# Adding the causal mask to a score tile's diagonal block: a TensorE matmul replaced by a VectorE addition

## The chip, the cores and the metric

The kernel runs on one NeuronCore of one Trainium2 chip. The metric is the device time of one execution in microseconds (us); lower is better. TensorE is called PE, its weight loads PEld, VectorE DVE, ScalarE ACT, GpSimd POOL.

## What is computed

Four sequences of 512 tokens, 256 features wide, go through six blocks, each adding to the residual stream x: a mixture of experts, latent attention (mla), the mixture of experts again, a gated feed-forward block with 2:4 sparsity, rotary attention (mha), and the feed-forward block again. The part of the reference that the change is about stands in both attention blocks, with 16 heads each (cut from the latent one):

```python
scores = jnp.einsum('bhqd,bhkd->bhqk', q_full, k_full) * scale
causal = jnp.triu(jnp.ones((s, s), dtype=bool), k=1)
scores = jnp.where(causal, -jnp.inf, scores)
```

A softmax over the keys and the product with the values follow, and then an output projection that is summed over the heads.

## The kernel before

Six blocks run one after the other: moe0, mla, moe1, ffn0, mha, ffn1. Everything is float32; a product is made of three float32r matmuls (`mm3`, lines 58 to 60: high by high, high by low, low by high), so most operands exist as a rounded high part, written by ACT, and a remainder, written by DVE.

Both attention blocks hold their softmax in the class `Core`. One step handles one head of one sequence, 64 steps in all (4 sequences of 16 heads). Each engine has its own written-out program for a step; the engines meet only through semaphores, and no scheduler moves anything. For each head:

- PE makes the scores of four row blocks of 128 queries, i = 0 to 3, block i against the first (i + 1) * 128 keys, in three parts (`PARTS`: block 3, then blocks 2 and 0, then block 1) into two PSUM banks (`pe_scores`, line 955). After the three matmuls of a block comes a fourth, line 961: the identity times the matrix `causal` (0 on and below the diagonal, -2^100 above), accumulated onto the last 128 columns of the block.
- DVE takes the negated row maximum of each block straight out of PSUM (`dve_max`, line 968), ACT the exponential and its row sum (`act_exp`, line 977), DVE the reciprocal and the scaling (`dve_norm`, lines 984 and 988).
- PE transposes the probabilities in three groups (`pe_turn`, line 1001), ACT copies each group out as the high part (`act_pT`, line 1009), DVE writes the remainder (`dve_pT`, line 1015), PE multiplies with the values (`pe_values`, line 1025), ACT and DVE split that result (lines 1034 or 1036, and `dve_oT_stacked` at 1048 or `dve_oT` at 1070), and PE adds its output projection into two banks (`pe_project_stacked`, line 1058, in mla; `pe_project`, through `mm3`, in mha).

The steps overlap: while a step n ends, the scores of head n + 1 are made. The order of a step on DVE in mla (line 1520) is: remainder of group 0 and of group 1 for head n; maxima of part 0 for head n + 1; remainder of group 2; maxima of part 1; normalisation of part 0; maxima of part 2; normalisation of part 1; remainder of head n's result (1048); normalisation of part 2; remainder of the queries of head n + 2 (1463). On PE (line 1318) it is: transposes of group 1, scores of part 0 for n + 1, transposes of group 2, scores of part 1, values, scores of part 2, transposes of a later query, projection of a later query, transposes of group 0 for n + 1, output projection of head n. The output projection waits for the remainder of the result (line 1054).

In mha a step has more work on PE: `project` (line 1703) makes queries, keys and values of head n + 3, 24 wide matmuls and four bias matmuls (line 1715). DVE also applies the sine half of the rotation (line 1876) and splits keys and queries (1880, 1883).

The matrix `causal` and the identity are made once by POOL in `setup`, in float32, and DVE copies both into float32r for the matmul (lines 289 and 290).

Of the kernel before, what the change touches and what calls it, by code (L numbers as in the profile page):

```python
# [14 lines left out]
F32R = mybir.dt.float32r  # L15
BF16 = mybir.dt.bfloat16
ALU = mybir.AluOpType
# [3 lines left out]
P = 128  # L21
# [34 lines left out]
def mm3(pe, out, w, x, start, stop):  # L56

    pe.matmul(out, w[0], x[0], start=start, stop=False, skip_group_check=True)  # L58
    pe.matmul(out, w[0], x[1], start=False, stop=False, skip_group_check=True)  # L59
    return pe.matmul(out, w[1], x[0], start=False, stop=stop, skip_group_check=True)  # L60
# [6 lines left out]
class Weights:  # L67
# [3 lines left out]
    def __init__(self, nc, name, ahead, place):  # L71

        self.nc, self.name, self.ahead = nc, name, ahead
        self.come = nc.alloc_semaphore(name + "_ahead")
        self.loads = {}
        self.end = nc.sbuf_usable_end // 32 * 32
        self.size = self.size_ahead = nc.sbuf_usable_end - self.end
        place(self)

    def sb(self, part, n, shape):  # L80


        self.end -= 4 * int(np.prod(shape[1:]))
        self.size = self.nc.sbuf_usable_end - self.end
        if part in self.ahead:
            self.size_ahead = self.size
        return self.nc.alloc_sbuf_tensor_at(f"{self.name}_nat_{n}", shape, F32, offset=self.end)
# [172 lines left out]
def setup(nc, c, x_in, weights):  # L260

    with ExitStack() as ctx:
        loaded = nc.alloc_semaphore("x_loaded")
        made = nc.alloc_semaphore("constants_made")
        shaped = nc.alloc_semaphore("constants_shaped")
        with nc.Block() as block:
            @block.sync
            def _(sp):
                sp.dma_start(c.x[:], x_in.rearrange("b (t p) d -> p (b t) d", p=P)).then_inc(loaded, 16)
                weights.load_ahead(sp)  # L270
                sp.wait_ge(loaded, 16)

            @block.gpsimd
            def _(pool):
                pool.memset(c.minus_half[:], -0.5).then_inc(made, 1)
                pool.memset(c.ident[:], 0.0).then_inc(made, 1)
                pool.memset(c.causal[:], 0.0).then_inc(made, 1)
                pool.memset(c.ones2[:], 1.0).then_inc(made, 1)
                pool.wait_ge(made, 4)
                pool.affine_select(out=c.ident[:], in_=c.ident[:], compare_op=ALU.not_equal, fill=1.0, base=0,  # L280
                                   pattern=[[-1, P]], channel_multiplier=1).then_inc(shaped, 1)

                pool.affine_select(out=c.causal[:], in_=c.causal[:], compare_op=ALU.is_ge, fill=MASKED, base=0,
                                   pattern=[[-1, P]], channel_multiplier=1).then_inc(shaped, 1)

            @block.vector
            def _(dve):
                dve.wait_ge(shaped, 2)
                dve.tensor_copy(c.ident_r[:], c.ident[:])
                dve.tensor_copy(c.causal_r[:], c.causal[:])  # L290
                dve.tensor_copy(c.ones2_r[:], c.ones2[:])


# [330 lines left out]
def ffn_weights(w):  # L624
    def place(self):
        self.up = {m: self.sb(m, m, [P, KD, FI]) for m in "gu"}
        self.down = self.sb("d", "d", [P, GB, 4 * D])
        for m, source in zip("gu", ("w_gate", "w_up")):
            self.loads[m] = [(self.up[m][:], w[source].rearrange("(k p) f -> p k f", p=P))]
        self.loads["d"] = [(self.down[:], w["w_down"].rearrange("(q p j) d -> p q (j d)", q=GB, j=4))]  # L630
    return place
# [290 lines left out]
class Core:  # L922
# [7 lines left out]
    def __init__(self, nc, ctx, name, c, rows, values, kT, qT, turn_bank):  # L930
        sb = lambda n, s, d=F32: ctx.enter_context(nc.sbuf_tensor(f"{name}_{n}", s, d))
        sem = lambda n: nc.alloc_semaphore(f"{name}_{n}")
        self.c, self.values, self.kT, self.qT, self.rows = c, values, kT, qT, rows
        self.y_bank, self.score_bank, self.turn_bank = c.bank[6:8], c.bank[0:2], turn_bank
        self.o_bank = c.bank[5]
        self.neg_max, self.sum, self.inv = sb("neg_max", [P, TB]), sb("sum", [P, TB]), sb("inv", [P, TB])
        self.p = sb("p", [P, ROWS])
        self.pT = [sb("pT_hi", [P, ROWS], F32R), sb("pT_lo", [P, ROWS], F32R)]

        place = nc.sbuf_base  # L940
        sb("oT_place", [P, S])
        self.oT_whole = nc.alloc_sbuf_tensor_at(name + "_oT_whole", [rows, S], F32, offset=place)
        self.oT = [nc.alloc_sbuf_tensor_at(name + "_oT_hi", [rows, S], F32R, offset=place), sb("oT_lo", [rows, S], F32R)]
        self.scored, self.max, self.exp, self.inverted = sem("scored"), sem("max"), sem("exp"), sem("inverted")
        self.normed, self.turned, self.pT_act, self.pT_dve = sem("normed"), sem("p_turned"), sem("pT_act"), sem("pT_dve")
        self.oT_again = sem("oT_again")
        self.summed, self.oT_act, self.oT_dve, self.y_done = sem("o_summed"), sem("oT_act"), sem("oT_dve"), sem("y_done")


# [5 lines left out]
    def pe_scores(self, pe, n, part):  # L955
        if part == 2:
            pe.wait_ge(self.exp, n * 3 + 1)
        for i in self.PARTS[part]:
            out = self.score(i)
            mm3(pe, out, [x[:, i * P:(i + 1) * P] for x in self.qT], [x[:, 0:(i + 1) * P] for x in self.kT], True, False)  # L960
            last = pe.matmul(out[:, i * P:(i + 1) * P], self.c.ident_r[:], self.c.causal_r[:], start=False, stop=True,  # L961
                             skip_group_check=True)
        last.then_inc(self.scored, 1)

    def dve_max(self, dve, n, part):
        dve.wait_ge(self.scored, n * 3 + part + 1)
        for i in self.PARTS[part]:
            last = dve.tensor_reduce(self.neg_max[:, i:i + 1], self.score(i), AX_X, ALU.max, negate=True)  # L968
        last.then_inc(self.max, 1)
# [972 lines left out]
def finish(nc, c, out):  # L1942
    stored = nc.alloc_semaphore("stored")
    with nc.Block() as block:
        @block.sync
        def _(sp):
            sp.dma_start(out.rearrange("b (t p) d -> p (b t) d", p=P), c.x[:]).then_inc(stored, 16)
            sp.wait_ge(stored, 16)


def program(nc, a, out, blocks=6, only=None):
    with ExitStack() as ctx:
        sb = lambda n, s, d=F32: ctx.enter_context(nc.sbuf_tensor(n, s, d))
        c = Common()
        c.x = sb("x", [P, NT, D])
        c.bank = [ctx.enter_context(nc.psum_tensor(f"bank{i}", [P, 512], F32)) for i in range(8)]
        c.minus_half = sb("minus_half", [P, 2 * TB])
        c.ident, c.ident_r = sb("ident", [P, P]), sb("ident_r", [P, P], F32R)
        c.causal, c.causal_r = sb("causal", [P, P]), sb("causal_r", [P, P], F32R)
        c.ones2, c.ones2_r = sb("ones2", [2, P]), sb("ones2_r", [2, P], F32R)  # L1960
        l0 = {k[len("L0_ffn_"):]: v for k, v in a.items() if k.startswith("L0_ffn_")}
        l1 = {k[len("L1_ffn_"):]: v for k, v in a.items() if k.startswith("L1_ffn_")}
        l0_attn, l1_attn = ({k[len("L0_attn_"):]: v for k, v in a.items() if k.startswith(l + "_attn_")} for l in ("L0", "L1"))

        todo = [(moe, "moe0", l0, moe_weights(l0), "g"), (mla, "mla", a, mla_weights(l0_attn), "xqo"),
                (moe, "moe1", l0, moe_weights(l0), "g"), (ffn, "ffn0", l1, ffn_weights(l1), "gud"),
                (mha, "mha", a, mha_weights(l1_attn), "qk"), (ffn, "ffn1", l1, ffn_weights(l1), "")]
        todo = todo[:blocks] if only is None else [todo[i] for i in only]
        weights = [Weights(nc, name, ahead, place) for _, name, _, place, ahead in todo] + [Weights(nc, "none", "", lambda self: None)]
        setup(nc, c, a["L0_attn_hidden_states"], weights[0])  # L1970
        for i, (block, name, arrays, _, _) in enumerate(todo):
            with nc.cleanup_on_exit():
                block(nc, c, name, arrays, weights[i], weights[i + 1])
        finish(nc, c, out)
# [33 lines left out]
```

## Time and profile before

| | |
|---|---|
| device time, median of 3 runs | 2596.07 us (2591.99 to 2596.5) |
| profiled execution, first to last instruction (span) | 2588.4 us |
| PE busy / PEld busy | 2362.7 us (91%) / 2077.6 us (80%) |
| DVE busy | 1765.3 us (68%) |
| ACT busy / POOL busy | 1268.2 us (49%) / 817.4 us (32%) |
| line 961: matmuls | 512 |
| line 968: row maxima | 512 |

The span is counted within the profiled execution, from its first to its last instruction; for that execution the profile gives no other time. The median of the runs shown is 7.7 us above it. Shares are averages over six blocks with different limits, so that the two attention blocks have to be read by themselves, in windows of the span: mla's heads lie at about 400 to 930 us, mha's at about 1490 to 2385 us. In a timeline, a row tells start, duration, engine, line, operation, output and inputs, shape and count; what stands in square brackets is the idle time of the engine ahead of it and what ended it.

### The profile page before, as it was taken

The page shows a single profiled execution, that of the slowest core. Times are in us where ns is not written, and L with a number is a line of the kernel's source. Part 1 is how long each engine was busy: PE and PEld are TensorE (multiplying, and loading weights), DVE is VectorE, ACT ScalarE, POOL GpSimd, SP SyncE. Part 2 cuts the span into 40 slices and gives each one's busy share as a digit, 9 for nine tenths or more (in the row PEclk, how much of TensorE's full clock was granted, in tenths as well). Part 3 has the DMA queues.
Part 4 walks back from the last instruction along what each step waited for, and adds up shares of the span by engine and source line. Part 5 has one row for each costly group of instructions (what it writes and reads, how often), then busy time and mean ns, then how long its engine had stood idle before and what let it go on. Part 6 is the DMA issues. An engine that isn't in the chain of part 4 may idle for free. (4 is left out here: it accounts for less than half of the span.)

```text
span 2588.4 us, 42995 instructions
## 1 busy us (share of the span) xinstructions
PE 2362.7 (91%) x14510; PEld 2077.6 (80%) x14510; DVE 1765.3 (68%) x3691; ACT 1268.2 (49%) x2924; POOL 817.4 (32%) x1047
## 2 busy tenths in 40 slices
PE   6999979999999969999597699999999999998696
PEld 5888768888998968888486588888888887887485
DVE  5455446888887874554686677767767776776785
ACT  3233246767676742322342455555555555554442
POOL 2000013222222310000135355545545554553244
PEclk8999888999998979999799899999999999999798
DMA  7000010000000030000200200000000000000100
GB/s 215 1 1 0 5 55 11 0 11 0 10 0 1 0 105 1 1 0 1 65 1 1 75 1 0 0 1 0 0 0 1 0 0 0 1 0 8 42 1 33
DMA packets 40112, 41.77 MB, mean 16 GB/s; under 512 B 11010, under 2 KB 37396, under 8 KB 39444
## 3 DMA queue, kind: packets, MB, share of 16 engines
q1 hardware_dynamic: 40020, 40.60, 5.2%
q8 instruction: 51, 0.84, 0.1%
q14 instruction: 41, 0.34, 0.0%
HBM read 34.83 MB, written 2.10 MB: 14 GB/s over the span
## 5 line engine op out<-in xcount | busy, mean ns | idle before, releaser
L1876 DVE TENSOR_TENSOR mha_part<-mha_raw,mha_sin 128x256 f32<-128x256 f32 x256 | 158.6, 622 | 143.3 <-ACT mha_raw L1799 143.3
L1799 ACT ACTIVATE mha_raw<-bank 128x384 f32<-128x384 f32 x256 | 125.5, 491 | 239.2 <-PE bank L1715 176.7
L525 ACT ACTIVATE moe_silu<-bank 128x512 f32<-128x512 f32 x112 | 67.1, 599 | 342.4 <-PE bank L60 342.4
L553 DVE TENSOR_TENSOR moe_h<-moe_silu,bank 128x512 f32<-128x512 f32 x112 | 77.0, 687 | 219.9 <-ACT moe_silu L525 219.3
L1855 POOL TENSOR_TENSOR mha_raw<-mha_raw,mha_cos 128x256 f32<-128x256 f32 x256 | 190.1, 742 | 103.8 <-DVE mha_part L1876 103.8
L1857 POOL TENSOR_TENSOR mha_raw<-mha_raw,mha_part 128x256 f32<-128x256 f32 x256 | 199.0, 777 | 20.1
L58 PE MATMUL bank<-mha_wqkv_hi,mha_xT_hi 128*128 (+1 forms) x512 | 195.2, 381 | 2.3 <-DVE mha_xT_lo L254 1.6
L1860 POOL TENSOR_TENSOR mha_v_lo<-mha_raw,mha_v_hi 128x512 fp32r<-128x512 f32 x64 | 82.3, 1286 | 317.7 <-ACT mha_v_hi L1804 317.7
L60 PE MATMUL bank<-mha_wqkv_hi,mha_xT_lo 128*128 (+1 forms) x512 | 173.7, 339 | 0.0
L59 PE MATMUL bank<-mha_wqkv_lo,mha_xT_hi 128*128 (+1 forms) x512 | 173.3, 339 | 0.0
L1442 POOL TENSOR_TENSOR mla_q_sin<-mla_q,mla_sin 128x128 f32<-128x128 f32 x128 | 56.1, 459 | 360.1 <-ACT mla_q L1370 360.1
L815 POOL TENSOR_TENSOR ffn_h_lo<-ffn_h,ffn_h_hi 128x512 fp32r<-128x512 f32 x64 | 96.6, 1541 | 211.9 <-ACT ffn_h_hi L776 211.9
L1015 DVE TENSOR_TENSOR mla_core_pT_lo<-bank,mla_core_pT_hi 128x384 fp32r<-128x384 f32 (+1 forms) x192 | 114.8, 599 | 67.2 <-ACT mla_core_pT_hi L1009 67.1
L977 ACT ACTIVATE mla_core_p<-bank,mla_core_neg_max 128x512 f32<-128x512 f32 (+3 forms) x256 | 134.2, 527 | 50.5 <-DVE mla_core_neg_max L968 50.4
L977 ACT ACTIVATE mha_core_p<-bank,mha_core_neg_max 128x512 f32<-128x512 f32 (+3 forms) x256 | 134.8, 532 | 48.5 <-DVE mha_core_neg_max L968 48.5
L968 DVE TENSOR_REDUCE mha_core_neg_max<-bank 128x1 f32<-128x512 f32 (+3 forms) x256 | 117.8, 480 | 47.2 <-PE bank L961 47.1
L1009 ACT ACTIVATE mla_core_pT_hi<-bank 128x384 fp32r<-128x384 f32 (+1 forms) x192 | 100.6, 525 | 100.4 <-PE bank L1001 100.3
L988 DVE TENSOR_SCALAR mha_core_p<-mha_core_p,mha_core_inv 128x512 f32<-128x512 f32 (+3 forms) x256 | 135.7, 550 | 6.8
L968 DVE TENSOR_REDUCE mla_core_neg_max<-bank 128x1 f32<-128x512 f32 (+3 forms) x256 | 118.6, 484 | 22.4 <-PE bank L961 22.1
L58 PE MATMUL bank<-moe_d_hi,moe_h_hi 128*128 128x256 f32 x448 | 127.6, 285 | 4.3 <-DVE moe_h_lo L563 4.3
L60 PE MATMUL bank<-moe_d_hi,moe_h_lo 128*128 128x256 f32 x448 | 125.3, 280 | 0.0
L59 PE MATMUL bank<-moe_d_lo,moe_h_hi 128*128 128x256 f32 x448 | 125.3, 280 | 0.0
(338 smaller groups left out, 8194.3 us busy)
## 6 DMA issues: line engine op xcount, KB each, us to landing
moe_nat_g<-in_L_ffn_exp_wg SPq DMA_DIRECT2D x2, 1408.0 KB, 11.5
moe_nat_u<-in_L_ffn_exp_wu SPq DMA_DIRECT2D x2, 1408.0 KB, 7.3
moe_nat_d<-in_L_ffn_exp_wd SPq DMA_DIRECT2D x4, 704.0 KB, 8.3
mla_batch<-mla_down SPq DMA_DIRECT2D x4, 640.0 KB, 3.2
x<-in_L_attn_hidden_states SPq DMA_DIRECT2D x1, 2048.0 KB, 8.3
mla_nat_o<-in_L_attn_w_o SPq DMA_DIRECT2D x1, 2048.0 KB, 9.8
ffn_nat_g<-in_L_ffn_w_gate SPq DMA_DIRECT2D x2, 1024.0 KB, 5.0
ffn_nat_u<-in_L_ffn_w_up SPq DMA_DIRECT2D x2, 1024.0 KB, 7.1
```

Source lines behind the costliest of these rows:

```text
L58: pe.matmul(out, w[0], x[0], start=start, stop=False, skip_group_check=True)
L59: pe.matmul(out, w[0], x[1], start=False, stop=False, skip_group_check=True)
L60: return pe.matmul(out, w[1], x[0], start=False, stop=stop, skip_group_check=True)
L968: last = dve.tensor_reduce(self.neg_max[:, i:i + 1], self.score(i), AX_X, ALU.max, negate=True)
L977: last = act.activation(self.row(i), self.score(i), ACT.Exp, bias=self.neg_max[:, i:i + 1], scale=1.0, accum_out=self.sum[:, i:i + 1])
L988: last = dve.tensor_scalar(self.row(i), self.row(i), self.inv[:, i:i + 1], None, ALU.mult)
L1009: act.activation(self.pT[0][:, col:col + width], self.turn_bank[part][:, 0:width], ACT.Copy).then_inc(self.pT_act, 1)
L1015: dve.tensor_tensor(self.pT[1][:, col:col + width], self.turn_bank[part][:, 0:width], self.pT[0][:, col:col + width].bitcast(F32), ALU.sub ...
L1799: act.activation(raw[:, t, :], t_bank[t][:, 0:W3], ACT.Copy).then_inc(s_raw, 1)
L1855: pool.tensor_tensor(mine, mine, cos[:, t, :].unsqueeze(1).broadcast_to([P, 2, DK]), ALU.mult).then_inc(s_cos, 1)
L1857: pool.tensor_tensor(raw[:, t, 0:QK], raw[:, t, 0:QK], part[:, t, :], ALU.add).then_inc(s_qk, 1)
L1876: dve.tensor_tensor(four(part[:, t, :]), four(raw[:, t, 0:QK])[:, :, ::-1, :], table, ALU.mult).then_inc(s_sin, 1)
```

## The change

Line 961 goes: the third matmul of `mm3` now closes the accumulation of a block. In `dve_max`, DVE adds the float32 matrix `causal` to the diagonal 128 x 128 block of each score tile, reading and writing PSUM in place, then signals a new semaphore, `masked`, and waits for it itself before the row maxima of that part. The two float32r copies in `setup` go, and so do their buffers.

```diff
@@ setup
                 dve.wait_ge(shaped, 2)
-                dve.tensor_copy(c.ident_r[:], c.ident[:])
-                dve.tensor_copy(c.causal_r[:], c.causal[:])
                 dve.tensor_copy(c.ones2_r[:], c.ones2[:])
@@ Core.__init__
-        self.oT_again = sem("oT_again")
+        self.oT_again, self.masked = sem("oT_again"), sem("masked")
@@ Core.pe_scores
         for i in self.PARTS[part]:
             out = self.score(i)
-            mm3(pe, out, [x[:, i * P:(i + 1) * P] for x in self.qT], [x[:, 0:(i + 1) * P] for x in self.kT], True, False)
-            last = pe.matmul(out[:, i * P:(i + 1) * P], self.c.ident_r[:], self.c.causal_r[:], start=False, stop=True,
-                             skip_group_check=True)
+            last = mm3(pe, out, [x[:, i * P:(i + 1) * P] for x in self.qT], [x[:, 0:(i + 1) * P] for x in self.kT], True, True)
         last.then_inc(self.scored, 1)
 
     def dve_max(self, dve, n, part):
         dve.wait_ge(self.scored, n * 3 + part + 1)
+        for i in self.PARTS[part]:
+            diagonal = self.score(i)[:, i * P:(i + 1) * P]
+            last = dve.tensor_tensor(diagonal, diagonal, self.c.causal[:], ALU.add)
+        last.then_inc(self.masked, 1)
+        dve.wait_ge(self.masked, n * 3 + part + 1)
         for i in self.PARTS[part]:
             last = dve.tensor_reduce(self.neg_max[:, i:i + 1], self.score(i), AX_X, ALU.max, negate=True)
         last.then_inc(self.max, 1)
@@ program
-        c.ident, c.ident_r = sb("ident", [P, P]), sb("ident_r", [P, P], F32R)
-        c.causal, c.causal_r = sb("causal", [P, P]), sb("causal_r", [P, P], F32R)
+        c.ident = sb("ident", [P, P])
+        c.causal = sb("causal", [P, P])
```

On DVE, in the part of a step of mla from the remainder of group 1 to that of the result, this stood before (`pT_lo` is the remainder of the transposed probabilities, `neg_max` the row maxima, `inv` the reciprocals):

```order
L1015 TENSOR_TENSOR mla_core_pT_lo<-bank,mla_core_pT_hi 128x384
L966 REGISTER_ALU
L968 TENSOR_REDUCE mla_core_neg_max<-bank 128x1 x2
L984 RECIPROCAL mla_core_inv<-mla_core_sum 128x1
L988 TENSOR_SCALAR mla_core_p<-mla_core_p,mla_core_inv 128x512
L966 REGISTER_ALU
L968 TENSOR_REDUCE mla_core_neg_max<-bank 128x1
L984 RECIPROCAL mla_core_inv<-mla_core_sum 128x1 x2
L988 TENSOR_SCALAR mla_core_p<-mla_core_p,mla_core_inv 128x384
L988 TENSOR_SCALAR mla_core_p<-mla_core_p,mla_core_inv 128x128
L1048 TENSOR_TENSOR mla_core_oT_lo<-bank,mla_core_oT_hi 64x512
```

In the changed program the same piece of DVE's list reads:

```order
L1016 TENSOR_TENSOR mla_core_pT_lo<-bank,mla_core_pT_hi 128x384
L962 REGISTER_ALU
L965 TENSOR_TENSOR bank<-bank,causal 128x128 x2
L969 TENSOR_REDUCE mla_core_neg_max<-bank 128x1 x2
L985 RECIPROCAL mla_core_inv<-mla_core_sum 128x1
L989 TENSOR_SCALAR mla_core_p<-mla_core_p,mla_core_inv 128x512
L962 REGISTER_ALU
L965 TENSOR_TENSOR bank<-bank,causal 128x128
L969 TENSOR_REDUCE mla_core_neg_max<-bank 128x1
L985 RECIPROCAL mla_core_inv<-mla_core_sum 128x1 x2
L989 TENSOR_SCALAR mla_core_p<-mla_core_p,mla_core_inv 128x384
L1049 TENSOR_TENSOR mla_core_oT_lo<-bank,mla_core_oT_hi 64x512
```

(The scaling of 128x128 ahead of the last row is as before.) Each set of maxima has the additions of its part ahead of it, four in a step with the one of part 0; nothing else changes its place, and line numbers behind the change are 1 higher in `Core`.

## Rows read from the trace of the kernel before

**Rows 1.** The page: the span, and busy time of each engine.

```profile
span 2588.4 us, 42995 instructions
PE 2362.7 (91%) x14510; PEld 2077.6 (80%) x14510; DVE 1765.3 (68%) x3691; ACT 1268.2 (49%) x2924; POOL 817.4 (32%) x1047
```

**Rows 2.** Windows: mla's heads, mha's, four regular steps of mla, one of mha.

```profile
core 0: us, PE busy (x) PEld busy (x) DVE busy (x) ACT busy (x) POOL busy (x), PEclk, DMA share, GB/s
400.00:930.00 530.00, 506.39 (x3702) 472.38 (x3700) 425.24 (x1105) 369.69 (x971) 146.12 (x249) 0.98 0.01 3
1490.00:2385.00 895.00, 877.07 (x5363) 759.86 (x5363) 644.05 (x1406) 497.16 (x1204) 464.06 (x620) 0.99 0.00 0
470.00:501.00 31.00, 30.91 (x235) 29.10 (x234) 25.81 (x69) 22.71 (x61) 9.40 (x16) 1.00 0.00 0
1876.70:1890.44 13.74, 13.74 (x89) 11.96 (x88) 10.21 (x22) 7.80 (x20) 7.44 (x11) 1.00 0.00 0
```

**Rows 3.** Timeline of DVE, one regular step of mla (603.3 to 611.8 us).

```profile
602.70 0.68 DVE L1048 TENSOR_TENSOR mla_core_oT_lo<-bank,mla_core_oT_hi 64x512 fp32r<-64x512 f32 x1
...
605.97 0.69 DVE L1015 TENSOR_TENSOR mla_core_pT_lo<-bank,mla_core_pT_hi 128x512 fp32r<-128x512 f32 x1 [0.89 <-ACT mla_core_pT_hi L1009]
606.58 0.68 DVE L968 TENSOR_REDUCE mla_core_neg_max<-bank 128x1 f32<-128x512 f32 x1
...
608.30 0.15 DVE L984 RECIPROCAL mla_core_inv<-mla_core_sum 128x1 f32<-128x1 f32 x1
608.49 0.49 DVE L988 TENSOR_SCALAR mla_core_p<-mla_core_p,mla_core_inv 128x512 f32<-128x512 f32 x1
609.19 0.42 DVE L968 TENSOR_REDUCE mla_core_neg_max<-bank 128x1 f32<-128x256 f32 x1 [0.21 <-PE bank L961]
...
610.43 0.68 DVE L1048 TENSOR_TENSOR mla_core_oT_lo<-bank,mla_core_oT_hi 64x512 fp32r<-64x512 f32 x1
```

**Rows 4.** Output projection of mla: timeline of PEld, then line 1058 by itself.

```profile
603.64 0.19 PEld L1058 LDWEIGHTS bank<-mla_wo_hi,mla_core_oT_hi 128*128 128x128 f32 x1 [0.26 <-issue]
...
L1058 PEldq FUSED_REGOPS  x48: 46/60/65, 416.7 to 903.3; - x48
L1058 PEldq ALU_OP  x48: 32/32/32, 416.8 to 903.4; - x48
```

**Rows 5.** Timeline of ACT in mla, the copy of transposed group 1.

```profile
605.34 0.60 ACT L1009 ACTIVATE mla_core_pT_hi<-bank 128x512 fp32r<-128x512 f32 x1 [0.85 <-PE bank L1001]
```

**Rows 6.** Timeline of PE in mla: the mask's matmul and what follows it.

```profile
606.75 0.22 PE L961 MATMUL bank<-causal_r,ident_r 128*128 128x128 f32 x1
606.81 0.28 PE L58 MATMUL bank<-mla_kT_hi,mla_qT_hi 128*128 128x128 f32 x1
...
607.15 0.27 PE L961 MATMUL bank<-causal_r,ident_r 128*128 128x128 f32 x1
607.25 0.28 PE L1025 MATMUL bank<-mla_core_pT_hi,mla_latent 128*128 128x128 f32 x1
```

**Rows 7.** Groups of DVE instructions by line and shape: count, busy us, mean ns.

```profile
L968 DVE TENSOR_REDUCE mla_core_neg_max<-bank 128x1 f32<-128x256 f32 x64 | 27.2, 425 | 18.6 <-PE bank L961 18.6
...
L1490 DVE TENSOR_TENSOR mla_k_sin<-mla_down,mla_sin 128x128 f32<-128x128 f32 x4 | 1.2, 290 | 0.0
```

**Rows 8.** Timeline of DVE, then PEld, in a regular step of mha.

```profile
1881.61 0.42 DVE L968 TENSOR_REDUCE mha_core_neg_max<-bank 128x1 f32<-128x256 f32 x1 [0.77 <-PE bank L961]
1882.15 0.75 DVE L1070 SCALAR_TENSOR_TENSOR mha_core_oT_lo<-bank,mha_bv,mha_core_oT_hi 128x512 fp32r<-128x512 f32 x1
1883.42 0.69 DVE L1880 SCALAR_TENSOR_TENSOR mha_kT_lo<-bank,mha_kT_hi 128x512 fp32r<-128x512 f32 x1 [0.53 <-ACT mha_kT_hi L1809]
...
1883.76 0.19 PEld L58 LDWEIGHTS bank<-mha_wo_hi,mha_core_oT_hi 128*128 128x128 f32 x1
```

**Rows 9.** Where the clock falls between sequences of mla: timeline of PE, then a window.

```profile
540.21 0.72 PE L1078 MATMUL bank<-mla_zero_row,ones_r 2*128 2x512 f32 x2 [2.22 <-DVE mla_latent L1478]
...
541.40:544.80 3.40, 3.40 (x14) 3.11 (x13) 1.46 (x3) 1.20 (x3) 0.00 (x0) 0.50 0.46 193
```

## The prediction

> **What bounds the kernel now.** I read the page first, then windows by stage, then one step of each attention block engine by engine. The page says that PE is the busiest engine, at 91% against 68% for DVE [rows 1]. The windows take that apart [rows 2]: PE is busy through both attention blocks, but the other engines differ. In four regular steps of mla (31 us, so 7.74 us a step) DVE works 25.81 us, 83% of the time; in a regular step of mha (13.74 us) it works 10.21 us, 74%. The change moves work from PE to DVE in both, so the question is in each block whether DVE or PE closes the loop from step to step.
>
> In mla it is DVE, or very nearly. Follow one step [rows 3]. DVE's remainder of group 1 starts at 605.97. From there DVE works through maxima, normalisations and the remainder of the result, which ends at 610.43 + 0.68 = 611.11: 5.14 us in which the list stands still only 0.21 us, waiting for the scores of part 2. One step earlier that remainder ended at 603.38. PE's first load of the output projection follows at 603.64 [rows 4]. The profile names nobody for the 0.26 us of idle time ahead of it, but the same line shows two register instructions on PE's queue, 48 times, once for each step inside the loops (60 and 32 ns); they stand behind the two waits of the projection, so the load cannot be issued before the remainder is there. After the projection PE transposes group 1, ACT copies it from 605.34, having waited 0.85 us for that and nothing else [rows 5], and DVE, having waited 0.89 us, takes up the remainder of group 1 at 605.97. From 603.38 to 605.97 is 2.59 us, and 5.14 + 2.59 = 7.73 us is the step. Thus the loop runs through DVE's list, and the 0.21 us is all the slack in it. The 0.89 us is no slack: DVE waits there for a chain that its own result started.
>
> In mha the loop is PE. PE is busy for the whole 13.74 us, and DVE has pauses in the middle of its list: 0.77 us ahead of the maxima of part 2 and 0.53 us ahead of the keys' remainder [rows 8].
>
> **The change, part by part.** *Removed on PE:* four matmuls a step. Their cost is not their duration but the distance to the next start. It is 0.06 us (606.75 to 606.81) where the next load is already done, and 0.10 us (607.15 to 607.25) where loads follow each other [rows 6]; three of the four in a step are of the first kind, so 0.28 us a step.
>
> *Added on DVE:* four additions of 128 x 128. No row has DVE writing to PSUM, so I bound it. A DVE tensor_tensor of that shape between SBUF tensors takes 290 ns [rows 7]; I take 0.29 us, since a remainder with one input in PSUM takes 0.69 us for 512 columns [rows 3], which leaves about as much when some 0.4 us go for the 384 columns fewer. Instructions that do not wait for each other overlap: the maximum at 606.58 starts 0.61 us after an instruction of 0.69 us, an overlap of 0.08. One that waits for the one before does not: the scaling at 608.49 starts 0.04 us after the reciprocal ended [rows 3]. The new wait makes the maxima such an instruction. So parts 0 and 2 each cost 0.29 + 0.04 = 0.33 us, part 1 with two additions 0.21 + 0.33 = 0.54, together 1.20 us a step. The lower end is four additions at a pitch of 0.21 with a wait that costs nothing: 0.84 us. The upper end is twice the columns, the 425 ns of a 256-column maximum [rows 7], for a write to PSUM that is dear: 0.47 + 0.82 + 0.47 = 1.76 us.
>
> The Trainium skill, page "VectorE: DVE Perf Modes", section on the DRAIN, says that a semaphore between chained Vector instructions costs nothing extra; by that the sum would sit at the lower end, which gives 2621 us below. The rows named above show an overlap of 0.08 without a wait and a gap of 0.04 with one, so I follow the rows.
>
> *The wait added:* DVE waits for itself, and all its later work of the step queues behind: maxima, the remainder of group 2 that the values need, both early normalisations and the remainder of the result. Those who then wait are ACT's exponentials and PE's output projection.
>
> *Setup:* two copies on DVE go, beside the load of x; nothing there waits for them. Zero.
>
> *Sum for mla.* All four additions lie between 605.97 and 611.11. The pause of 0.21 disappears (the scores of part 2 come no later relative to the chain, and DVE now reaches them about 0.87 us later). So a step grows by 1.20 - 0.21 = 0.99 us to 8.72. The 0.28 us saved on PE lies off that chain: between projection and ACT's copy there is no mask matmul. ACT keeps up: it gets the maxima of part 1 later, but its two exponentials run beside DVE's scaling of part 0 and its work on part 2. For 63 steps with a next head, 0.99 x 63 = +62 us. With the ends 0.84 and 1.76: +40 and +98.
>
> *Sum for mha.* The additions push DVE's list 1.20 us back, of which 0.77 fall into the pause ahead of part 2. The remainder of the result, at 1882.90 before, ends near 1883.25; PE wants it for the load at 1883.76 [rows 8], or, with 0.28 saved and 0.26 of waiting and register work, at about 1883.2. So it is just in time, and the pause of 0.53 takes up the rest. PE keeps its gain: 0.28 x 52 regular steps (12 in the loop and one behind it, four times) = -15 us; the others, around changes of the sequence, wait for DVE or ACT anyway: zero. With dear additions the remainder comes some 0.5 us later and a step grows by about 0.2: +10 us.
>
> *Together* +62 - 15 = +47 us on the profiled execution's 2588.4 us [rows 1], or 2635; the median of the runs stands 7.7 us above that span, so **2643 us**. The ends: +40 - 15 gives 2621, +98 + 10 gives 2704.
>
> **The rivals.** *PE stays the bound everywhere (faster).* The additions then fit into DVE's idle time in mla, 0.21 + 0.89 = 1.10 us a step, nearly the 1.20 added, and every step in both blocks loses 0.28 us on PE: 63 x 0.28 + 15 = 33 us less, **2563 us**. It decides at the output projection: if the 0.26 us ahead of its load are register work that runs whether or not DVE is done, the remainder may come later for free. For it speaks that the profile names no releaser there; against it that the register instructions stand behind the wait in the program, and that the load follows DVE's end, not PE's own, by the same 0.26. Chance 0.08. The Trainium skill, page "Perfetto Trace Analysis", section on the most-contended engine, advises to relieve the engine with the highest occupancy, for TensorE by its weight loads; PEld's 80% is above DVE's 68% [rows 1], and by that rule this would be the outcome. The window of mla shows why it need not be: a loop's length is a chain, not a share.
>
> *The clock falls in mla.* PE would be idle some 1.5 us in each step of 8.72 (7.74 less the 0.26 gap and the 0.28 saved are 7.2 of work). The granted clock is 1.00, the 2.4 GHz level, in regular steps [rows 2]; after a pause of 2.22 us between sequences it is 0.50, the 1.2 GHz level [rows 9]. The new pauses should be single ones of some 0.5 us, ahead of the transposes of group 0 and of the projection. If the clock fell for good, the 1.66 us from the projection's load to ACT's copy would at most double: 63 x 1.66 = +105 more, **2748 us**. Chance 0.06.
>
> *Dear additions:* writing PSUM takes DVE clearly longer than the nearest rows say; up to **2704 us** by the upper end. Chance 0.10.
>
> **How the numbers follow.** Forecast 0.76; the three rivals 0.24. The forecast's own range is 2618 to 2680: add costs near the rows, and mha between its full gain and none. The stated range, 2618 to 2690, leaves out the faster rival, the fallen clock and the dearer half of the dear additions. Two kernels within 0.2% of each other, about 5 us, can hardly be told apart here. Faster by more than that is the first rival and little else, 0.09; within it, 0.03, a mixture in which mla's loss equals mha's gain; slower, 0.88.
>
> **What would show it.** In the changed profile a regular step of mla should be 8.6 to 8.8 us, with no pause of DVE ahead of the maxima of part 2, an addition near 0.29 us and the first load of line 1058's successor still 0.26 us behind the end of the result's remainder. PE should pause ahead of the transposes of group 0 and of the projection, at a granted clock of 1.00. A regular step of mha should be 13.45 to 13.6 us. A step of mla at 7.5 us refutes the chain; additions far from 0.29 us refute the price; mha at 13.74 or more means that DVE's remainder holds PE there too.

## The result, and the profile after

The changed kernel takes 2625.86 us (median of 4 runs, 2624.66 to 2628.93), the kernel before 2594.03 us (median of 4, 2590.9 to 2596.5). The ratio is 1.0131, with a 95% interval from 1.0116 to 1.0145: slower by about 32 us. Forecast were 2643 us, in a range from 2618 to 2690, and slower at 0.88. The direction and the range held; the size was overestimated, by 15 us of 47. Some 5 us of the distance between 2643 and 2625.86 have nothing to do with the change: the 7.7 us that the prediction added to the span were for the most part a difference between two executions. Every run on record is 1.7 to 2.0 us above its own span, and the median of the changed kernel stands 3.0 us above the span below.

The page of the changed kernel, the lines that answer to [rows 1]:

```profile
span 2622.9 us, 42481 instructions
PE 2355.1 (90%) x13998; PEld 2028.5 (77%) x13998; DVE 1898.8 (72%) x4201; ACT 1269.5 (48%) x2924; POOL 811.4 (31%) x1047
```

512 matmuls went from PE and 510 instructions net came to DVE (512 additions, less two copies). By these shares PE would still be the bound. The span grew by 34.5 us. Where it grew is read from ACT's copies of each head's result, one for each step: first and last start of mla's, then of mha's, before the change:

```profile
L1034 ACT ACTIVATE mla_core_oT_hi<-bank x64: 591/594/597, 414.6 to 930.7; 128x512 fp32r<-128x512 f32 x64
...
L1036 ACT ACTIVATE mha_core_oT_hi<-bank,mha_bv x48: 687/687/689, 1498.7 to 2341.8; 128x512 fp32r<-128x512 f32 x48
L1036 ACT ACTIVATE mha_core_oT_whole<-bank,mha_bv x16: 687/688/688, 1663.5 to 2386.3; 128x512 f32<-128x512 f32 x16
```

And after:

```profile
L1035 ACT ACTIVATE mla_core_oT_hi<-bank x64: 591/594/597, 415.7 to 984.3; 128x512 fp32r<-128x512 f32 x64
...
L1037 ACT ACTIVATE mha_core_oT_hi<-bank,mha_bv x48: 687/690/692, 1556.2 to 2376.8; 128x512 fp32r<-128x512 f32 x48
L1037 ACT ACTIVATE mha_core_oT_whole<-bank,mha_bv x16: 687/688/691, 1716.7 to 2421.8; 128x512 f32<-128x512 f32 x16
```

mla's 63 distances took 930.7 - 414.6 = 516.1 us and now take 568.6: **+52.5**. mha's took 887.6 and now take 865.6: **-22.0**. Between mla's last and mha's first it is 571.9 instead of 568.0, +3.9; the pieces ahead of mla and behind mha, +1.1 and -1.0, cancel.

The windows of the changed kernel, the same 31 us of mla (now 3.6 regular steps) and one step of mha, in the columns of [rows 2]:

```profile
470.00:501.00 31.00, 28.66 (x200) 24.71 (x199) 26.51 (x74) 19.25 (x51) 9.42 (x16) 1.00 0.00 0
1611.10:1624.46 13.36, 13.36 (x84) 11.50 (x83) 11.29 (x27) 7.77 (x20) 7.47 (x10) 1.00 0.00 0
```

In mla PE now stands still for 2.34 of 31 us, which it did for 0.09; the granted clock stays at 1.00, the 2.4 GHz level. In mha PE has no gap. DVE's timeline, one step of mla, answers to [rows 3]:

```profile
617.81 0.69 DVE L1016 TENSOR_TENSOR mla_core_pT_lo<-bank,mla_core_pT_hi 128x512 fp32r<-128x512 f32 x1 [0.91 <-ACT mla_core_pT_hi L1010]
618.41 0.29 DVE L965 TENSOR_TENSOR bank<-bank,causal 128x128 f32<-128x128 f32 x1
618.74 0.69 DVE L969 TENSOR_REDUCE mla_core_neg_max<-bank 128x1 f32<-128x512 f32 x1
619.35 0.55 DVE L1016 TENSOR_TENSOR mla_core_pT_lo<-bank,mla_core_pT_hi 128x384 fp32r<-128x384 f32 x1
619.81 0.49 DVE L965 TENSOR_TENSOR bank<-bank,causal 128x128 f32<-128x128 f32 x2
620.33 0.76 DVE L969 TENSOR_REDUCE mla_core_neg_max<-bank 128x1 f32<-128x384 f32 x2
621.00 0.15 DVE L985 RECIPROCAL mla_core_inv<-mla_core_sum 128x1 f32<-128x1 f32 x1
621.19 0.49 DVE L989 TENSOR_SCALAR mla_core_p<-mla_core_p,mla_core_inv 128x512 f32<-128x512 f32 x1
621.59 0.29 DVE L965 TENSOR_TENSOR bank<-bank,causal 128x128 f32<-128x128 f32 x1
621.92 0.42 DVE L969 TENSOR_REDUCE mla_core_neg_max<-bank 128x1 f32<-128x256 f32 x1
622.26 0.21 DVE L985 RECIPROCAL mla_core_inv<-mla_core_sum 128x1 f32<-128x1 f32 x2
...
623.16 0.68 DVE L1049 TENSOR_TENSOR mla_core_oT_lo<-bank,mla_core_oT_hi 64x512 fp32r<-64x512 f32 x1
...
626.42 0.69 DVE L1016 TENSOR_TENSOR mla_core_pT_lo<-bank,mla_core_pT_hi 128x512 fp32r<-128x512 f32 x1 [0.90 <-ACT mla_core_pT_hi L1010]
```

The reader is to see three things. From the remainder of group 1 to the end of the result's remainder (623.16 + 0.68 = 623.84) the list now takes 6.03 us, where it took 5.14, and nothing in it waits for another engine any more. From there to the next remainder of group 1 it is 2.58 us, as before (2.59). So the step is 6.03 + 2.58 = 8.61 us, and all of its growth lies inside DVE's list. And the third addition, at 621.59, starts at once where DVE waited 0.21 us for PE before [rows 3].

The group of the additions by line (count, busy us, mean ns, idle time ahead of them), and PE's timeline at the end of the step:

```profile
L965 DVE TENSOR_TENSOR bank<-bank,causal 128x128 f32<-128x128 f32 x512 | 136.6, 290 | 3.0 <-PE bank L60 2.7
```

```profile
623.18 0.55 PE L1002 MATMUL bank<-ident,mla_core_p 128*128 128x128 f32 x3 [0.39 <-DVE mla_core_p L989]
624.11 0.38 PE L1059 MATMUL bank<-mla_wo_hi,mla_core_oT_hi 128*128 x1 [0.38 <-DVE mla_core_oT_lo L1049]
```

An addition that reads and writes PSUM takes 290 ns, the price that was taken from one between SBUF tensors [rows 7]. And PE now waits in the two places that the prediction named, the transposes of group 0 and the output projection, 0.39 and 0.38 us, both times for DVE.

### The profile page after: what moved, and what is told of

Same layout as the page of the kernel before. It is cut to its first block and busy times, and to the rows that moved or that the text cites. A ratio compares the mean times of both kernels' runs of the same rounds, so it can differ in the third digit from the quotient of the medians.

```text
span 2622.9 us, 42481 instructions
## 1 busy us (share of the span) xinstructions
PE 2355.1 (90%) x13998; PEld 2028.5 (77%) x13998; DVE 1898.8 (72%) x4201; ACT 1269.5 (48%) x2924; POOL 811.4 (31%) x1047
## 5 line engine op out<-in xcount | busy, mean ns | idle before, releaser
L1877 DVE TENSOR_TENSOR mha_part<-mha_raw,mha_sin 128x256 f32<-128x256 f32 x256 | 167.9, 658 | 136.9 <-ACT mha_raw L1800 136.9
L965 DVE TENSOR_TENSOR bank<-bank,causal 128x128 f32<-128x128 f32 x512 | 136.6, 290 | 3.0 <-PE bank L60 2.7
L1002 PE MATMUL bank<-ident,mla_core_p 128*128 128x128 f32 x640 | 110.6, 292 | 26.0 <-DVE mla_core_p L989 24.7
```

The source lines that it names most:

```text
L965: last = dve.tensor_tensor(diagonal, diagonal, self.c.causal[:], ALU.add)
L1002: last = pe.transpose(self.turn_bank[part][:, col + (i - j) * P:col + (i - j + 1) * P], self.row(i)[:, j * P:(j + 1) * P], self.c.ident[:])
L1877: dve.tensor_tensor(four(part[:, t, :]), four(raw[:, t, 0:QK])[:, :, ::-1, :], table, ALU.mult).then_inc(s_sin, 1)
```

## The experiments

All kernels below hand `Core` two tuples, the parts whose mask DVE adds and those whose mask PE adds, for mla and mha separately. With them the code reads:

```diff
 class Core.pe_scores
-            last = mm3(pe, out, [x[:, i * P:(i + 1) * P] for x in self.qT], [x[:, 0:(i + 1) * P] for x in self.kT], True, True)
+            last = mm3(pe, out, [x[:, i * P:(i + 1) * P] for x in self.qT], [x[:, 0:(i + 1) * P] for x in self.kT], True,
+                       part not in self.on_pe)
+            if part in self.on_pe:
+                last = pe.matmul(out[:, i * P:(i + 1) * P], self.c.ident_r[:], self.c.causal_r[:], start=False, stop=True,
+                                 skip_group_check=True)
 class Core.dve_max
-        for i in self.PARTS[part]:
-            diagonal = self.score(i)[:, i * P:(i + 1) * P]
-            last = dve.tensor_tensor(diagonal, diagonal, self.c.causal[:], ALU.add)
-        last.then_inc(self.masked, 1)
-        dve.wait_ge(self.masked, n * 3 + part + 1)
+        if part in self.on_dve:
+            for i in self.PARTS[part]:
+                diagonal = self.score(i)[:, i * P:(i + 1) * P]
+                last = dve.tensor_tensor(diagonal, diagonal, self.c.causal[:], ALU.add)
+            last.then_inc(self.masked, 1)
+            dve.wait_ge(self.masked, n * len(self.on_dve) + self.on_dve.index(part) + 1)
```

The changed kernel is (0, 1, 2) on DVE in both blocks; the kernel before is (0, 1, 2) on PE in both. Ratios are against the kernel before, run beside each. A step's length is the distance between starts of the result's remainder; what is given is the median over one profiled execution, which a regular step meets within 0.05 us.

### The change in one block alone

```diff
 mha_only
+ mla: on_dve=(), on_pe=(0, 1, 2)
+ mha: on_dve=(0, 1, 2), on_pe=()
 mla_only
+ mla: on_dve=(0, 1, 2), on_pe=()
+ mha: on_dve=(), on_pe=(0, 1, 2)
```

> The change in mha alone; mla keeps the matmul. Theory (mla's loop runs through DVE's list, mha's through PE): mla steps 7.74 us as before, mha steps 13.38, about 22 us less over mha's steps, so 22 us below the kernel before: 2572 us, faster than both. Rival (the two blocks disturb each other through the clock or what runs ahead, and the 0.36 us a step in mha is not PE's): mha's steps go back towards 13.74 and the time is within 5 us of before.

> The change in mla alone; mha keeps the matmul. Theory: mla steps 8.61, mha steps 13.74, about 53 us over before: 2647 us. Rival as in the run before: mla's steps differ from 8.61 by more than 0.05.

`mha_only`: 2574.78 us, ratio 0.9940 (0.9927 to 0.9954); steps of 7.73 us in mla and 13.39 in mha. `mla_only`: 2645.0 us, ratio 1.0205 (1.0188 to 1.0222); 8.61 and 13.74. The steps are those of the theory. Of the 22 us expected from mha alone 15.2 came (2589.97 to 2574.78); in the profile of that run mha takes 870.2 us, not 865.6, with two pauses of DVE at changes of sequence, which are told of below. One step of mha in `mha_only`, in the columns of the windows:

```profile
1551.83:1565.23 13.40, 13.40 (x84) 11.53 (x84) 11.33 (x27) 7.81 (x19) 7.46 (x10) 1.00 0.00 0
```

So the same edit is a gain in one block and a loss in the other, and the two add up: +2.05% and -0.60% give +1.45%, the upper edge of the interval of both together. `mha_only` is faster than the kernel before and than the changed one.

### No mask, and the mask twice

```diff
 no_mask
+ mla and mha: on_dve=(), on_pe=()
 both_masks
+ mla and mha: on_dve=(0, 1, 2), on_pe=(0, 1, 2)
```

> The mask is left out altogether, neither matmul nor addition, so the softmax runs over all keys of a tile. Theory: mha steps 13.38, since additions cost nothing there. In mla DVE's list lost 0.30 us a step to waiting for the scores of part 2 (0.21 of pause and 0.08 of overlap), which earlier scores give back: steps of 7.43 us, total about 2594 - 19 - 22 = 2553. Rival (a step of mla is PE's work plus what is fixed): 7.74 - 0.36 = 7.38 or, with the 0.26 us ahead of the projection gone as well, 7.12. If DVE's additions cost mha something, its steps come below 13.38.

> The changed kernel with the mask's matmul put back, so that the mask is added twice (exponentials of masked keys stay 0). Theory: in mla PE is off the chain, so steps stay at 8.61 (within 0.05); in mha PE is the chain, so steps go back to 13.74; total about 2626 + 22 = 2648. Rival (PE's saving counts in mla too, and the additions cost 1.24 a step): mla steps of 8.97, total 2670.

`both_masks`: 2646.8 us, ratio 1.0222 (1.0204 to 1.0240); 8.62 us in mla, 13.74 in mha, as the theory had it. With the additions on DVE, giving PE its four matmuls back costs mla nothing; and with the matmuls on PE, the additions on DVE cost mha nothing.

`no_mask`: 2567.63 us, ratio 0.9917 (0.9897 to 0.9937). Its step of mha is 13.39 us, as expected: that of the changed kernel, so the additions cost mha nothing here either. Its step of mla is **7.68 us**, and this missed: the theory had 7.43, taking the whole pause of DVE away, the rivals less still. DVE's timeline, and ACT's beside it, show what took the pause's place:

```profile
605.54 0.74 DVE L977 TENSOR_REDUCE mla_core_neg_max<-bank 128x1 f32<-128x384 f32 x2
...
606.39 0.49 DVE L997 TENSOR_SCALAR mla_core_p<-mla_core_p,mla_core_inv 128x512 f32<-128x512 f32 x1
606.79 0.42 DVE L977 TENSOR_REDUCE mla_core_neg_max<-bank 128x1 f32<-128x256 f32 x1
607.38 0.22 DVE L993 RECIPROCAL mla_core_inv<-mla_core_sum 128x1 f32<-128x1 f32 x2 [0.16 <-ACT mla_core_p L986]
```

```profile
606.32 0.58 ACT L986 ACTIVATE mla_core_p<-bank,mla_core_neg_max 128x384 f32<-128x384 f32 x1 [0.35 <-DVE mla_core_neg_max L977]
...
607.14 0.20 ACT L986 ACTIVATION_READ_ACCUMULATOR mla_core_p<-bank,mla_core_neg_max 128x1 f32 x1
```

The maxima of part 2 follow without a pause (606.79), but the reciprocals of part 1 now stand 0.16 us for ACT. The maxima of part 1 end at 606.28, ACT needs until 607.34 for the two exponentials and their sums, and the reciprocals start at 607.38: 1.10 us from maxima to reciprocals. In the kernel before that distance was 1.14 in the step of [rows 3], in the changed one it is 622.26 - 621.09 = 1.17. So two chains run side by side there, DVE's list and ACT's exponentials, and of the pause of 0.21 only 0.06 could be had back, 7.735 to 7.68. By its median the distance is 1.09 us in this run and in three further on (`mla_part0`, `mla_part1`, `early_add2`), whose additions differ.

### One part at a time

The new theory (A in the expectations, against B, the floor of 7.43): a step is 7.68 us plus what the additions put on DVE ahead of the maxima of part 1, in full; the addition of part 2 stands beside ACT's exponentials and costs next to nothing, unless it has to wait for PE's scores, as it would alone. mha is as in the changed kernel.

```diff
 mla_part0
+ mla: on_dve=(0,), on_pe=(1, 2)
 mla_part1
+ mla: on_dve=(1,), on_pe=(0, 2)
 mla_part2
+ mla: on_dve=(2,), on_pe=(0, 1)
```

> In mla only part 0 is masked by DVE, parts 1 and 2 by the matmul; mha as in the change. Theory A (from the run without a mask: ahead of the second normalisation two chains run side by side, DVE's own list and ACT's exponentials of part 1, and the second has no slack): 7.68 of the run without a mask + 0.32 for one addition with its wait = 8.00 us a step. Theory B (the prediction's account: DVE's list alone, with 0.30 us of slack ahead of part 2): 7.43 + 0.32 = 7.75. mha 13.38 in both.

> In mla only part 1 (two row blocks) is masked by DVE. Theory A: 7.68 + 0.53 = 8.21 us a step. Theory B: 7.43 + 0.53 = 7.96.

> In mla only part 2 is masked by DVE. The path from PE's projection through the scores of part 2 to the maxima of part 2 closes the loop in the kernel before; an addition behind those scores lies on it, so theory A gives 7.74 - 0.06 for the matmul + 0.33 = 8.01 us a step. Theory B (only the list counts): 7.43 + 0.33 = 7.76. If the addition hides behind ACT's exponentials as in the changed kernel, 7.74 or less.

Measured were 8.01, 8.21 and 8.00 us, within 0.01 of A and 0.24 or more above B. (One run each, 2586.61, 2601.43 and 2600.85 us, beside 2592.91 for the kernel before, so their totals have no interval.) In the first two the reciprocals of part 1 wait 0.16 and 0.17 us for ACT, as without any mask. The third costs 0.32 us alone, though it costs little together with the others, and its row says why:

```profile
610.39 0.30 DVE L973 TENSOR_TENSOR bank<-bank,causal 128x128 f32<-128x128 f32 x1 [0.15 <-PE bank L60]
610.73 0.42 DVE L977 TENSOR_REDUCE mla_core_neg_max<-bank 128x1 f32<-128x256 f32 x1
```

With nothing ahead to hold DVE up, the addition still has to wait for PE's scores, which are late by 0.15 us, and then it stands behind that wait instead of beside ACT's work.

### The third addition moved out of the way of its wait

```diff
 early_add2 (the changed kernel, mla)
+                        core.dve_mask(dve, n + 1, 2)
                         core.dve_norm(dve, n + 1, 0)
-                        core.dve_max(dve, n + 1, 2)
+                        core.dve_max(dve, n + 1, 2, early=True)
```

`dve_mask` is the loop of additions with its signal; with `early`, `dve_max` only waits for the signal. Two instructions, the reciprocal and the scaling of part 0, now lie between the third addition and the maxima that need it.

> The changed kernel with, in mla's steps, the addition of part 2 issued ahead of the normalisation of part 0, so that two instructions stand between it and the maxima that wait for it. Theory A: the wait's price (0.08 of lost overlap and 0.03 of gap) goes, until ACT's exponentials of part 1 hold the list: 8.61 - 0.06 to 0.10, 8.51 to 8.55 us a step. If a semaphore between two DVE instructions costs nothing: 8.61.

Measured was a step of 8.54 us (one run, 2624.11 us). DVE's timeline:

```profile
606.25 0.76 DVE L980 TENSOR_REDUCE mla_core_neg_max<-bank 128x1 f32<-128x384 f32 x2
606.92 0.29 DVE L972 TENSOR_TENSOR bank<-bank,causal 128x128 f32<-128x128 f32 x1
607.12 0.15 DVE L996 RECIPROCAL mla_core_inv<-mla_core_sum 128x1 f32<-128x1 f32 x1
...
607.71 0.42 DVE L980 TENSOR_REDUCE mla_core_neg_max<-bank 128x1 f32<-128x256 f32 x1
608.09 0.23 DVE L996 RECIPROCAL mla_core_inv<-mla_core_sum 128x1 f32<-128x1 f32 x2
```

Nothing was taken away, only moved, and the step is about 0.07 us shorter. The reciprocal starts 0.20 us after the addition, before that one ends (607.21), and from the end of the maxima of part 1 to the second reciprocals it is 608.09 - 607.01 = 1.08 us, against 1.17: back at what ACT allows. In the changed kernel the maxima start 0.03 to 0.04 us after the addition they wait for has ended, while instructions that wait for none overlap the one before by 0.08 to 0.09; here that wait has other work in it, and 0.07 us of the difference come back before ACT's chain is the floor. The Trainium skill, page "VectorE: DVE Perf Modes", section "The DRAIN you can't avoid", says of a chain of eight copies on the Vector engine that a semaphore after each costs nothing extra. For this list of mixed instructions the trace does not agree, by that 0.07 us; as the run moves work and keeps the semaphore, it does not tell the price of the semaphore from that of the dependence.

## Why the prediction was right, and where it was not

**The loop of mla runs through DVE: right, with a link left out.** The profile after shows DVE's list without a pause, the rest of the loop unchanged at 2.58 us, and PE waiting for DVE in the two places that were named. `both_masks` shows it the other way round: with the additions on DVE, what PE does less is worth nothing there. But in the kernel before DVE's list waits for PE, 0.21 us ahead of the maxima of part 2 [rows 3], and what it waits for is PE's stretch from the projection to the scores of part 2, in which PE has no gap and which holds the mask's matmuls. A window on it, before the change:

```profile
603.65:609.16 5.51, 5.51 (x41) 5.29 (x42) 4.41 (x10) 3.45 (x9) 2.34 (x4) 1.00 0.00 0
```

That stretch closed the loop before, and led ACT's chain by the 0.06 us that `no_mask` gains. The prediction looked for mask matmuls between the projection and ACT's copy alone, where there are none. `mla_part2` bears the reading out: with an addition put behind that stretch the step is 8.00 us, where 7.74 - 0.06 + 0.33 had been expected.

**The price of an addition: right.** Forecast 0.29 us, measured 290 ns over 512 of them. What the first two sets put on the step was forecast at 0.33 and 0.54 and is 0.33 and 0.53 (8.01 and 8.21 against 7.68). The dear additions of the third rival did not come.

**The step that failed: "a step grows by 1.20 - 0.21 = 0.99 us".** Measured is 0.88, from 7.735 to 8.615. Against a step without any mask, 7.68, the sum is 0.33 + 0.53 + 0.07 = 0.93, and the masks on PE had cost 0.06, so 0.87. Two terms were mis-sized, with opposite signs. The third addition was put at its full 0.33 and cost 0.07, since it lies beside ACT's exponentials of part 1. (The 0.07 is what 8.61 leaves when the other additions are taken off; `early_add2`, with all additions, has 8.54 = 7.68 + 0.33 + 0.53, so there the third costs nothing.) The pause was taken at its full 0.21 and was worth 0.06, for the same reason. The sentence behind both is "ACT keeps up": the prediction looked whether ACT would be late, not by how little it was early, 0.06 us. The lower end of the sum, 2621 us with a wait that costs nothing, lies nearer to the result than the forecast does. That is luck: parts 0 and 1 cost what they were forecast to cost with the wait.

**All 63 steps alike: not right.** Of the 63 distances 47 grew by 0.88 on average, but the other 16, at the ends and around the changes of sequence, by 0.71, with single ones from -0.9 to 2.0. The mean over 63 is 52.5 / 63 = 0.83, where the sum took 0.99: +52.5 instead of +62.

**mha stays bound by PE and keeps its gain: right; 0.28 us a step was too little.** The steps are 13.385 us against 13.74, so 0.355, and 52 of them give -18.5 us. The forecast priced each matmul by the distance to the next start. The timeline of PE, scores of part 1 before the change (its two mask matmuls in it), and after, shows what that misses:

```profile
1877.91 0.42 PE L58 MATMUL bank<-mha_kT_hi,mha_qT_hi 128*128 128x384 f32 x1
...
1878.51 0.22 PE L961 MATMUL bank<-causal_r,ident_r 128*128 128x128 f32 x1
1878.57 0.27 PE L58 MATMUL bank<-mha_kT_hi,mha_qT_hi 128*128 128x128 f32 x1
1878.68 0.28 PE L59 MATMUL bank<-mha_kT_lo,mha_qT_hi 128*128 128x128 f32 x1
...
1879.02 0.28 PE L1025 MATMUL bank<-mha_core_pT_hi,mha_v_hi 128*128 128x128 f32 x1
```

```profile
1619.96 0.42 PE L58 MATMUL bank<-mha_kT_hi,mha_qT_hi 128*128 128x384 f32 x1
...
1620.57 0.22 PE L58 MATMUL bank<-mha_kT_hi,mha_qT_hi 128*128 128x128 f32 x1
1620.63 0.27 PE L59 MATMUL bank<-mha_kT_lo,mha_qT_hi 128*128 128x128 f32 x1
...
1620.85 0.27 PE L1026 MATMUL bank<-mha_core_pT_hi,mha_v_hi 128*128 128x128 f32 x1
```

From the first matmul to the values it was 1.11 us and is 0.89: 0.22 for two matmuls, where the distances say 0.06 + 0.11. Behind a wide matmul the first narrow one is followed after only 0.06 us; that short distance was the mask's and is now that of the first score matmul. Why it is short the rows do not show: the prediction had the next load done by then, but here PEld starts it at 1878.52, with the mask's matmul. From there PEld starts a load every 0.10 to 0.12 us (to 1878.96), and in such a stretch a removed matmul was worth one of these distances, not the one behind itself. Part 0 saves 0.06 and part 2 0.08.

**The rest of the 34.5 us.** 52.5 - 18.5 = 34.0 is what the regular and irregular steps of mla and the regular ones of mha give. The other -3.5 of mha lies around changes of sequence, where the prediction had zero. Some 2 us of it are a gain: against `mla_only`, whose mha is that of the kernel before and where DVE has no such pause, the changed kernel's mha is 20.6 us shorter (886.2 to 865.6; `both_masks` and `no_mask` have 886.0 and 865.3). The rest, 887.6 - 886.2 = 1.4, is a difference between single executions. In the profile before, DVE stands there once for 2.50 us, for nothing that the profile names; in the profile after it never does; in `mla_part0`, whose mha is the same program as the changed kernel's, it does so twice, for 4.49 and 4.43 us, and mha takes 874.3 us there, not 865.6; in `mha_only` the two are 2.55 and 2.42 us. DVE's timeline, of before and then of `mla_part0`:

```profile
1726.95 1.16 DVE L1015 TENSOR_TENSOR mha_core_pT_lo<-bank,mha_core_pT_hi 128x384 fp32r<-128x384 f32 x2 [2.50 <-issue]
```

```profile
1734.61 1.16 DVE L1024 TENSOR_TENSOR mha_core_pT_lo<-bank,mha_core_pT_hi 128x384 fp32r<-128x384 f32 x2 [4.49 <-issue]
```

Likewise the +3.9 us between mla's last and mha's first result, which the prediction had not: in the ten profiles this distance lies between 567.1 and 575.4 us without following the mask (568.0 before, 571.9 after, 574.2 without a mask, 567.5 in `mha_only`). What sets it was not tried and stays open.

**The faster rival** (0.08) needed the 0.26 us ahead of the projection's load to be register work that runs regardless of DVE. In the loop of the changed kernel PE's loads stand for 0.61 us, long enough to have done that work, and the load still comes 624.10 - 623.84 = 0.26 us behind DVE's end:

```profile
624.10 0.19 PEld L1059 LDWEIGHTS bank<-mla_wo_hi,mla_core_oT_hi 128*128 128x128 f32 x1 [0.61 <-issue]
```

That rival is refuted. The shares spoke for it: in four steps of mla before the change PEld was busy 29.10 of 31 us and DVE 25.81 [rows 2]. Yet `no_mask`, which takes the four matmuls from PE and adds nothing, gains 0.06 us a step in mla, and 0.35 in mha. The Trainium skill, page "Perfetto Trace Analysis", section "Identifying the Most-Contended Engine", says to optimize the engine with the highest occupancy first, with TensorE judged by its weight loads. For mla these runs do not agree with it, as relief of PE was worth 0.06 of 7.74 us there; for mha they do.

**The falling clock** (0.06) did not come: 1.00 in regular steps, with two pauses of 0.4 us in each. Over the whole of mla, changes of sequence included, the mean is 0.97, where it was 0.98.

## What to carry to other kernels

Decide for each stage which engine closes the loop from step to step before work is moved between engines; the same edit was worth -0.36 us a step in the block that PE bounds and +0.88 in the one that DVE's list bounds, so make it in the one block alone. A pause on the critical engine is only worth what the second-latest chain leaves of it: before a pause is counted as slack, or an addition as a cost, find out by how much the next input behind it is early. A kernel that leaves the disputed work out altogether shows that floor in one run.

## What the runs showed of the hardware

- A DVE addition of 128 x 128 float32 that reads and writes PSUM took 290 ns, the same as between SBUF tensors.
- A DVE instruction that waits for the one just before it on DVE started 0.03 to 0.04 us after that one's end, one that waits for none 0.08 to 0.09 us before it; other work put into one such wait shortened the step by 0.07 us (`early_add2`).
- PE's first load of mla's projection came 0.24 to 0.26 us after the DVE instruction that it waits for in all 48 steps where two register instructions stand behind the wait (624.10 against 623.84), and 0.11 to 0.12 us after it in all 16 at the ends of the sequences, which have none. No run took the register instructions out by themselves. In the case below the profile names ACT, but ACT's line 1044 had ended at 550.61, ahead of DVE:

```profile
550.19 0.69 DVE L1049 TENSOR_TENSOR mla_core_oT_lo<-bank,mla_core_oT_hi 64x512 fp32r<-64x512 f32 x1
```

```profile
550.99 0.19 PEld L1059 LDWEIGHTS bank<-mla_wo_hi,mla_core_oT_hi 128*128 128x128 f32 x1 [0.47 <-ACT mla_core_oT_lo L1044]
```

- DVE stood still for 2.4 to 4.7 us at one or two of mha's changes of sequence in four of the ten profiles (the kernel before, `mha_only`, `mla_part0`, `mla_part2`) and never so in the other six, with no releaser that the profile names.
